# A table of PSUM banks and new order tables, graph 0's rows loaded first, and three of four normalisations applied on GpSimd

### What is the reference?

```python
for layer in (L0_additive, L1_multihead, L2_edge_types, L3_additive):
    h = maximum(layernorm(x), 0)       # (x - mean) / sqrt(var + 1e-5)
    x = x + layer(h, adj)
# L0, L3: Wh = h @ W; e = leaky_relu(f_i + f_j), masked by adj
#         softmax(e) @ Wh   (L0 then takes elu)
# L1: 8 heads of 32: softmax(q k^T / sqrt(32), masked by adj) v, then Wo, bo
# L2: e_c = leaky_relu((h * a_c) @ h^T, 0.2) where adj == c+1;
#     softmax(e) @ h
```

### What does the change do?

The five order tables are replaced. The rings are replaced by a table that names the bank of each step. A step `affine` on GpSimd writes x * rstd + bias for layers 0, 1 and 3; the rectifier for these layers is applied in `turn_copy`, after the transposes. Layer 2 keeps `relu` on ScalarE. The queue of the sync engine starts with x and adj of graph 0 and then takes the biases; the weights and the score vectors are loaded by ScalarE's queue. VectorE does its part of the weights' setup ahead of the first step that isn't statistics. The highest stage number goes from 4 to 5. The diff, cut (VectorE's, ScalarE's and most of TensorE's table are left out):

```diff
 PE_ORDER = [
-    (1, "probs_turn", 0, 2, 0), (1, "probs_turn", 0, 1, 0), (0, "turn", 0, 1), (0, "turn", 0, 0),
-    (1, "probs_turn", 0, 1, 1), (1, "probs_turn", 0, 0, 1), (1, "scores", 0, 2, 2), (1, "scores", 0, 0, 0),
...
-    (1, "output", 1), (1, "output", 0), (0, "gather", 0, 0), (0, "gather", 0, 1), (0, "gather", 0, 3), (1, "census"),
-    (1, "turn", 2, 0), (1, "turn", 2, 1), (0, "gather", 0, 2), (1, "edge", 1), (1, "edge", 0), (1, "edge", 2),
-    (1, "edge", 3), (0, "turn", 1, 0), (0, "turn", 1, 1), (1, "edge_rest"), (0, "qk", 0), (0, "qk", 1), (0, "qk", 2),
-    (0, "v", 1), (0, "qk", 3), (1, "edge_turn", 2), (1, "edge_turn", 0), (1, "edge_turn", 1), (1, "edge_turn", 3),
-    (0, "v", 0), (1, "edge_gather", 0), (0, "scores", 0, 1, 0), (0, "scores", 0, 2, 0), (1, "edge_gather", 1),
...
+    (2, "census"), (2, "edge", 2), (2, "edge", 0), (2, "edge", 3), (2, "edge", 1), (2, "edge_rest"), (1, "turn", 1, 0),
+    (1, "turn", 1, 1), (1, "qk", 0), (1, "qk", 1), (1, "qk", 3), (1, "qk", 2), (2, "edge_turn", 2), (2, "edge_turn", 3),
+    (2, "edge_turn", 0), (2, "edge_turn", 1), (1, "v", 1), (2, "edge_gather", 3), (2, "edge_gather", 2),
+    (1, "scores", 0, 3, 0), (1, "scores", 0, 0, 1), (1, "scores", 0, 0, 0), (2, "edge_gather", 1), (1, "scores", 0, 1, 1),
+    (2, "edge_gather", 0), (1, "scores", 0, 2, 1), (1, "probs_turn", 0, 0, 1), (1, "probs_turn", 0, 0, 0),
+    (1, "scores", 0, 2, 0), (1, "probs_turn", 0, 1, 1), (1, "probs_turn", 0, 3, 0), (1, "v", 0),
+    (1, "probs_turn", 0, 2, 0), (0, "turn", 0, 0), (1, "scores", 0, 1, 0), (0, "turn", 0, 1), (1, "scores", 0, 3, 2),
...
+    (1, "spread", 1), (1, "mix", 1, 2), (1, "mix", 1, 3), (2, "gather", 3, 1), (1, "output", 1), (1, "output", 0),
+    (0, "gather", 0, 0), (0, "gather", 0, 1), (0, "gather", 0, 3), (1, "turn", 2, 1), (1, "turn", 2, 0),
+    (0, "gather", 0, 2),
 ]
...
 POOL_ORDER = [
-    (2, "rstd", 0), (2, "convert"), (4, "rstd", 3), (3, "edge_clear"), (3, "add_bias"), (3, "rstd", 2), (2, "rstd", 1),
+    (3, "rstd", 0), (3, "affine", 0), (5, "rstd", 3), (4, "edge_clear"), (5, "affine", 3), (3, "convert"), (4, "rstd", 2),
+    (3, "rstd", 1), (3, "affine", 1), (3, "add_bias"),
 ]
 
 SP_ORDER = [
-    (3, "copy_adjT"), (2, "turn_adj"), (1, "load_adj"), (4, "store"), (1, "load_x"), (2, "part", 0), (2, "stack", 0),
-    (2, "copy_adjc"), (2, "part", 1), (2, "stack", 1),
+    (3, "copy_adjT"), (2, "turn_adj"), (1, "load_x"), (2, "part", 0), (2, "stack", 0), (2, "part", 1), (1, "load_adj"),
+    (2, "copy_adjc"), (4, "store"), (2, "stack", 1),
 ]
 
...
-RINGS = {'front': (0, 1, 2), 'mixed': (3,), 'back': (4, 5, 6, 7)}
-def RING_OF(name, args):
-    if name in ("census", "edge", "edge_gather", "edge_turn", "output",) or (name, args[0]) in (("gather", 3), ("peak", 3), ("project", 3), ("target", 3), ("turn", 2), ("turn", 3),):
-        return "back"
-    if name in ("mix",):
-        return "mixed"
-    return "front"
+BANK_TABLE = {
+    "census": {(): 1},
+    "edge": {(2,): 5, (0,): 6, (3,): 2, (1,): 7},
+    "turn": {(1, 0): 2, (1, 1): 5, (0, 0): 4, (0, 1): 7, (3, 0): 2, (3, 1): 0, (2, 1): 1, (2, 0): 7},
...
-        relu_done = [done(ACT_ORDER, "relu", l) for l in range(4)]
+        normalized = [done(ACT_ORDER, "relu", l) if l == 2 else done(POOL_ORDER, "affine", l) for l in range(4)]
...
+        class Once:
+            def __init__(self, emit):
+                self.emit, self.pending = emit, True
+            def ahead_of(self, needed):
+                if needed and self.pending:
+                    self.pending = False
+                    self.emit()
...
-            def const(dst, src):
-                sp.dma_start(dst, src).then_inc(consts_in, 16)
-            def row(v, first, size):
-                return v[first:first + size].rearrange("(o d) -> o d", o=1).partition_broadcast(P).squeeze(1)
-            for k, w in enumerate((Wq, Wk, Wv, Wo, W3)):
-                const(raw_weight(k), w.rearrange("(c p) d -> p c d", p=P))
-            const(w0, W0.rearrange("(c p) e -> p c e", p=P))
-            const(src_bc[:, 0], row(a0_vec, 0, D))
-            const(dst_bc[:, 0], row(a0_vec, D, D))
-            const(src_bc[:, 1], row(a3_vec, 0, D))
-            const(dst_bc[:, 1], row(a3_vec, D, D))
-            const(bv_bc[:, :], row(bv, 0, D))
-            const(bo_bc[:, :], row(bo, 0, D))
+            def bias(dst, src):
+                sp.dma_start(dst, src).then_inc(biases_in, 16)
+            sp.dma_start(x_new[:, :, :], x_nodes[0]).then_inc(x_in.sem, 16)
+            sp.dma_start(adj_in[:, :, :], adj_rows[0]).then_inc(adj_landed.sem, 16)
+            bias(bv_bc[:, :], row_to_all(bv, 0, D))
+            bias(bo_bc[:, :], row_to_all(bo, 0, D))
             for f, b in enumerate((bq, bk)):
                 for gr in range(GROUPS):
-                    const(qk_bias[:, 2 * gr + f:2 * gr + f + 1],
-                          b[gr * P:(gr + 1) * P].rearrange("(p o) -> p o", o=1))
+                    bias(qk_bias[:, 2 * gr + f:2 * gr + f + 1],
+                         b[gr * P:(gr + 1) * P].rearrange("(p o) -> p o", o=1))
             for c, a in enumerate((e0, e1, e2, e3)):
                 for k in range(DC):
-                    const(edge_a[:, c, k:k + 1], a[k * P:(k + 1) * P].rearrange("(p o) -> p o", o=1))
+                    bias(edge_a[:, c, k:k + 1], a[k * P:(k + 1) * P].rearrange("(p o) -> p o", o=1))
 
             def one_pass(now):
                 for name, args in now.steps(SP_ORDER):
+                    if name in ("load_x", "load_adj") and isinstance(now.graph, int) and now.graph == 0:
+                        continue
...
+                    if name == "affine":
+                        l, = args
+                        i, x = half_of(l), layer_input(l)
+                        moved = turned[l + 1].count(pool, graph - 1) if l == 0 else None
+                        ready = rstd_ready[l].count(pool, graph)
+                        pool.wait_ge(consts_chain, 1)
+                        pool.wait_ge(rstd_ready[l].sem, ready)
+                        if l == 0 and (not isinstance(graph, int) or graph > 0):
+                            pool.wait_ge(turned[1].sem, moved)
+                        for t in range(NT):
+                            last = nc.gpsimd.tensor_scalar(hs[i][:, t], x[:, t], rstd[:, l, t:t + 1], norm_bias[:, l, t:t + 1],
+                                                           ALU.mult, ALU.add)
+                        last.then_inc(normalized[l].sem, 1)
...
+            def weight(dst, src):
+                act.dma_start(dst, src).then_inc(weights_in, 16)
+            weight(w0, W0.rearrange("(c p) e -> p c e", p=P))
+            weight(src_bc[:, 0], row_to_all(a0_vec, 0, D))
+            weight(dst_bc[:, 0], row_to_all(a0_vec, D, D))
+            for k, w in enumerate((Wq, Wk, Wv, Wo, W3)):
+                weight(raw_weight(k), w.rearrange("(c p) d -> p c d", p=P))
+            weight(src_bc[:, 1], row_to_all(a3_vec, 0, D))
+            weight(dst_bc[:, 1], row_to_all(a3_vec, D, D))
+            def scale_query_bias():
+                act.wait_ge(biases_in, BIAS_DMAS * 16)
+                nc.scalar.mul(qk_bias[:, 0::2], qk_bias[:, 0::2], -QK_SCALE).then_inc(bias_scaled, 1)
+                act.wait_ge(bias_scaled, 1)
+            query_bias = Once(scale_query_bias)
...
                     if name == "relu":
                         l, = args
                         i, x = half_of(l), layer_input(l)
-                        if l in (0, 2):
-                            turned[l + 1].wait(act, graph - 1)
+                        turned[3].wait(act, graph - 1)
                         rstd_ready[l].wait(act, graph)
                         for t in range(NT):
                             last = nc.scalar.activation(hs[i][:, t], x[:, t], ACT.Relu, bias=norm_bias[:, l, t:t + 1],
                                                         scale=rstd[:, l, t:t + 1])
-                        last.then_inc(relu_done[l].sem, 1)
+                        last.then_inc(normalized[l].sem, 1)
                     if name == "turn_copy":
                         l, k = args
                         if l == 0:
@@ -742,7 +801,8 @@
                         if l == 2:
                             projected[3].wait(act, graph - 1)
                         turned[l].wait(act, graph, ("turn", l, k))
-                        nc.scalar.copy(hT[half_of(l)][:, k], banks[bank_of["turn", l, k]][:, :]).then_inc(turn_copied[l].sem, 1)
+                        nc.scalar.activation(hT[half_of(l)][:, k], banks[bank_of["turn", l, k]][:, :],
+                                             ACT.Copy if l == 2 else ACT.Relu).then_inc(turn_copied[l].sem, 1)
...
-            dve.wait_ge(consts_in, CONST_DMAS * 16)
+            def weights_setup():
+                dve.wait_ge(weights_in, WEIGHT_DMAS * 16)
...
+            weights_ready = Once(weights_setup)
...
+                    weights_ready.ahead_of(name not in ("stats", "moments"))
...
```

(164 more changed lines are left out.)

33 lines of the change are left out of this document (4 added, 29 removed), and 8 rows, old and new, of the table BANK_TABLE.

### Where does the old version spend its time?

The page is one execution under the profiler, slowest core; times in us unless marked ns, Lnnn a source line. Parts: engine busy times, 40 slices in busy tenths (PEclk is TensorE's granted clock), DMA queues, the critical chain, the costliest instruction groups (busy, mean ns, idle before and its releaser), DMA issues.

```text
span 3148.4 us, 65755 instructions
## 1 busy us (share of the span) xinstructions
PE 2902.6 (92%) x21620; PEld 2139.3 (68%) x21620; DVE 2375.6 (75%) x6234; ACT 2304.5 (73%) x5250; POOL 348.3 (11%) x362
## 2 busy tenths in 40 slices
PE   4899999999999999999999999999999999999995
PEld 2577666776666776666777666777666776666763
DVE  2677777787777787777787777787777787778773
ACT  2787777877777877777887777887777887777872
POOL 0111100111100111100111110111110111110100
PEclk9999999999999999999999999999999999999997
DMA  2222121222221222121222121222121122121110
GB/s 77 68 75 72 64 81 47 67 73 67 66 80 47 67 73 68 65 80 47 67 73 71 62 80 48 65 73 74 59 80 50 63 73 78 56 80 52 48 51 11
DMA packets 223938, 204.59 MB, mean 65 GB/s; under 512 B 82304, under 2 KB 199296, under 8 KB 223872
## 3 DMA queue, kind: packets, MB, share of 16 engines
q1 hardware_dynamic: 223872, 203.75, 20.2%
HBM read 103.03 MB, written 50.33 MB: 49 GB/s over the span
## 4 chain that ended last, share of the span: by engine, by line
PE 65%; ACT 18%; DVE 6%; issue 5%; POOL 3%; ACTq 1%; DVEq 0%; POOLq 0%
PE bank L1138 41%; PE bank L1132 17%; PE bank L1225 6%; ACT attend_probs L795 4%; ACT hs L734 3%; ACT hT L745 3%; POOL rstd L687 2%; ACT back_probs L768 2%; ACT row_scores L786 2%; DVE stats L892 2%; ACT ha L721 1%; DVE attend_probs L999 1%; DVE mv L897 1%; ACT elu_pos L774 1%; ACT elu_exp L775 1%
## 5 line engine op out<-in xcount | busy, mean ns | idle before, releaser
L989 DVE CUSTOM_DVE_ANT_0 row_scores<-bank,mask 128x512 f32<-128x512 f32 x1024 | 682.7, 688 | 265.0 <-issue 180.5
L786 ACT ACTIVATE row_scores<-row_scores,rowmin 128x512 f32<-128x512 f32 x1024 | 736.7, 722 | 36.7 <-DVE rowmin L989 36.7
L1132 PE MATMUL bank<-ident,row_scores 128*128 128x128 f32 x4096 | 556.3, 276 | 13.6 <-ACT row_scores L786 2.3
L1132 PEld LDWEIGHTS bank<-ident,row_scores 128*128 128x128 f32 x4096 | 460.5, 141 | 115.0 <-issue 52.3
L795 ACT COPY attend_probs<-bank 128x512 f32<-128x512 f32 x768 | 428.1, 589 | 82.5 <-PE bank L1132 63.2
L687 POOL TENSOR_TENSOR rstd<-veps,minus_half 128x4 f32<-128x4 f32 x128 | 130.4, 1019 | 2723.6 <-DVE veps L900 2723.6
L1138 PE MATMUL bank<-ks,qs 96*128 96x512 f16 x1024 | 355.6, 383 | 16.5 <-DVE attend_probs L999 7.2
L734 ACT ACTIVATE hs<-xs,norm_bias,rstd 128x256 f32<-128x256 f32 x384 | 200.2, 602 | 174.9 <-POOL norm_bias L690 174.9
L1138 PE MATMUL bank<-w_scored,hT 128*128 128x258 f32 x1024 | 271.0, 398 | 32.8 <-ACT wh L751 23.8
L1225 PE MATMUL bank<-attend_probs,values 128*32 128x128 f32 x8192 | 277.3, 276 | 0.0
L1138 PE MATMUL bank<-hT,ha 128*128 128x512 f32 x512 | 229.9, 602 | 31.8 <-ACT ha L721 31.8
(11 more groups left out here) (105 smaller groups left out, 4536.4 us busy)
## 6 DMA issues: line engine op xcount, KB each, us to landing
adj_in<-in_adj SPq DMA_DIRECT2D x32, 1024.0 KB, 5.5
qs<-head_parts SPq DMA_DIRECT2D x192, 128.0 KB, 2.4
ks<-head_parts SPq DMA_DIRECT2D x192, 128.0 KB, 2.7
x_new<-in_x SPq DMA_DIRECT2D x32, 512.0 KB, 3.8
head_parts<-hi SPq DMA_DIRECT2D x64, 256.0 KB, 2.1
head_parts<-lo SPq DMA_DIRECT2D x64, 256.0 KB, 2.4
adjc<-adjc SPq DMA_DIRECT2D x32, 512.0 KB, 3.3
adjT<-adjT SPq DMA_DIRECT2D x32, 512.0 KB, 2.9
```

Of the source, the lines that this page charges most:

```text
L786: nc.scalar.activation(row_scores[:, slot], row_scores[:, slot], ACT.Exp, scale=-1.0, bias=rowmin[:, gr, n:n + 1], accum_out=row_den[:, gr ...
L989: nc.vector.tensor_tensor_reduce(out=row_scores[:, slot_of(gr, hh, t)], in0=banks[bank_of["scores", gr, hh, t]][:, :], in1=mask[0][:, t], ...
L1132: last = nc.tensor.transpose(bank[:, t * P:(t + 1) * P], src(t), ident[:, :])
```

### How fast was the old version?

| what | value |
|---|---|
| the profiled execution: its own time, its span | 3150.24 us, 3148.4 us |
| TensorE (PE) busy | 2902.6 us (92%), 21620 matmuls |
| VectorE (DVE), ScalarE (ACT), GpSimd (POOL) busy | 2375.6, 2304.5, 348.3 us |
| PE from 455 to 2800 us | 2228.09 of 2345 us busy, 16843 matmuls, granted clock 1.00 |
| PE from 0 to 30 us | 6.19 us busy |
| PE from 3060 to 3148.4 us | 50.07 us busy, granted clock 0.78 |
| chain that ended last, by engine | PE 65%, ACT 18%, DVE 6%, issue 5%, POOL 3% |

### What did the forecast say?

The prediction took TensorE to bound the kernel, with only 4.7 us idle a graph to regain. From 3150 us it took 26 us for the loop and 8 us for the start: 3116 us, range 3065 to 3158 us.

### Faster or slower?

The edit saved 2.6% of the run time.

The changed kernel took 3068.39 us (3066.01 to 3075.23) against 3149.8 us (3148.62 to 3150.45) for the kernel before: a ratio of 0.9742, 95% interval 0.973 to 0.9754, or 81 us. The profiled execution took 3066.01 us, its span is 3064.1 us.

What follows compares the result with a forecast made beforehand.

Steps and rivals of the forecast that it cites:

- The term for the loop: In the loop over 32 graphs: shorter waits and a freer ScalarE cut TensorE's idle time by 0.8 us a graph, 26 us.
- The ceiling under that term: TensorE in the loop: the same matmuls keep 89.4 us busy a graph, so at most the 4.7 us idle can return.
- ScalarE's relief: Normalisations of three layers: moving four 602 ns tiles each to GpSimd frees ScalarE about 2 us, three times a graph.
- The strongest way to slower: Layer 1's chain: GpSimd affine tiles of about 1.2 us add over 2 us a graph, giving about 3180 us; slower: 0.13.
- The start: Before the first projection: with x loaded first, statistics run near 5 us instead of 23.53 us, saving 8 us.

### Why was the prediction right in its direction and too small in its size?

The forecast was 3116 us, a gain of 34 us; measured were 3068.4 us and 81 us. The main cause of the measured gain is that TensorE no longer waits for PSUM banks to be read: with the old orders and nothing but a table of banks in place of the rings, the kernel was faster by 52 us (ratio 0.9836). The new orders, which could not run on the rings, bring some 26 us more (0.9824 with all of the change but them, 0.9742 with them). The early loads bring 6 us. The move to GpSimd shows no gain of its own: alone it costs 11 us, and under the new orders ScalarE, with one step in a better place, is 65 us faster.

- **The term for the loop, 0.8 us a graph, 26 us, put down to shorter waits and a freer ScalarE together.** This is the step that failed. Measured were 2.3 us a graph, 71.7 us over 31 intervals. The forecast named the freer choice of banks but gave it no price; it priced only the chain of the normalisations. A table of banks alone took 44.8 us out of the 31 intervals. The trace of before had the clue: TensorE waited 18.8 us for the copies to wh, ahead of products that don't read wh, and started 53 ns after the copy that emptied their bank.
- **The ceiling under that term: "the busy 89.4 us stay", so only 4.7 us of idle time a graph can come back.** The ceiling did not bind, as the loop gained 2.3 us, but its reason was wrong and hid the bank waits. The busy time of the same matmuls went from 89.6 to 88.0 us a graph, counted over 21 whole graphs, the idle time only from 4.7 to 4.1. A matmul is booked as busy until its modelled end, about 0.2 us after the next could have started, so short waits hide in it. Counted from start to start, gaps ahead of TensorE's steps were 8.9 us a graph, not 4.7, and 2.5 us of them ended within 0.13 us of the release of the bank to be filled; in the changed kernel 0.2 us. The Trainium skill says in Perfetto Trace Analysis, Identifying the Most-Contended Engine, that the matmul's busy share is "not a good measure of how close you are to roofline", and tells the reader to use the weight loads' busy share and the share of the peak rate instead. The trace agrees with the first: the same matmuls are busy for 1.6 us a graph less. The weight loads' busy time is 66.3 us a graph before and 67.1 after, far below the 94.3 and 92.1 that a graph takes, so it would not have set a ceiling of 4.7 us.
- **ScalarE's relief.** The price of a tile was right: 0.55 us on GpSimd, within the 0.24 to 0.59 us that were forecast, and a little less than ScalarE's 0.60. That this would free TensorE was wrong. With the affine steps alone moved, the kernel was 11 us slower (1.0032) though ScalarE had 147 us less to do in 2345 us. In the new orders the place decides: with ScalarE doing these tiles the kernel took 3083.7 us, 15 us more than the changed kernel, and with layer 3's tiles two places earlier in ScalarE's order 3003.3 us (0.9526), 65 us less.
- **The strongest way to slower** was a longer chain ahead of layer 1's turn through slow GpSimd tiles. The waits are real, but mostly elsewhere and smaller, and the tiles aren't slow: ahead of layer 1's turn TensorE waits 1.19 us a graph, with ScalarE 0.95; ahead of layer 3's 1.35 us, and none with ScalarE early. For layer 3 the trace shows the queue and not the tile's speed: GpSimd clears `edge` for 1.8 us between layer 3's bias and its tiles.
- **The start, 8 us.** The first attention product came 12.6 us sooner, 11.0 by the early loads alone; but alone they moved the time by only 6 us (span 9.1), since the loop took 2.1 us back. The part was sized well for the kernel's time, too small for the start. The end of the span, 171.3 us after the last graph's first attention product, didn't move.
